# Another order of the instructions on all engine queues of a gated cross-attention and quantised feed-forward kernel

## What was changed

Only the order of calls in the queues changes (with the waits written beside them); no instruction is added or taken out, and the sizes and buffers stay. In the opening, the transposition and key projections of batch 0, the filling matmuls (spare) and the queries of batch 1 stand in other places. In the slot, score pairs 4 to 7 stand later on TensorE, the transposition of the maxima stands ahead of the last part of the output projection, and GpSimd adds the blocks of pair 5 only after the cuts of pairs 6 and 7. In the ending, all exponentials stand ahead of the first silu, and the weigh calls, gates and output projections are woven anew. The transfers' queue and VectorE's queue are ordered anew in the same stages. The core of the diff:

```diff
--- before.py
+++ after.py
@@ -387,59 +387,59 @@
                     sp.dma_start(s2[:], rows[:, 2 * I:NW * P].broadcast_to((P, H))).then_inc(f["steps_loaded"], DMA)
 
                 def opening():
+                    load_rows(1)
                     load_weights(0)
-                    load_rows(1)
                     spread_k_hi(0, 0)
                     spread_k_hi(0, 1)
-                    load_context(1)
                     spread_k_lo(0, 0)
-                    spread_k_hi(0, 2)
                     spread_k_lo(0, 1)
                     spread_k_lo(0, 2)
+                    load_context(1)
                     spread_q_hi(0, 0)
                     spread_q_lo(0, 0)
                     spread_q_hi(0, 1)
+                    spread_q_hi(0, 2)
                     spread_q_lo(0, 1)
                     spread_q_lo(0, 2)
+                    load_rows(2)
                     spread_q_lo(0, 3)
-                    load_rows(2)
-                    spread_q_hi(0, 2)
                     spread_q_hi(0, 3)
                     spread_k_lo(0, 3)
+                    spread_k_hi(0, 2)
...
@@ -693,100 +693,100 @@
                     weights(2)
 
                 def slot(b):
+                    select(b, 0)
+                    split_context(b + 2)
                     rsqrt1(b + 3)
-                    split_context(b + 2)
-                    select(b, 0)
+                    add_blocks(b, 0)
                     select(b, 1)
-                    add_blocks(b, 0)
                     add_blocks(b, 1)
                     select(b, 2)
+                    select(b, 3)
                     add_blocks(b, 2)
-                    select(b, 3)
                     add_blocks(b, 3)
+                    low_k(b + 2, 0)
                     select(b, 4)
+                    low_k(b + 2, 1)
+                    low_t(b + 3, 0)
                     add_blocks(b, 4)
-                    low_k(b + 2, 0)
-                    low_k(b + 2, 1)
                     select(b, 5)
-                    low_t(b + 3, 0)
+                    select(b, 6)
+                    low_t(b + 3, 1)
+                    select(b, 7)
                     add_blocks(b, 5)
-                    low_t(b + 3, 1)
-                    select(b, 6)
                     add_blocks(b, 6)
-                    select(b, 7)
                     add_blocks(b, 7)
-                    weights(b + 2)
                     quantise(b - 2, 0)
                     quantise(b - 2, 1)
                     rsqrt2(b - 1)
+                    weights(b + 2)
...
-                    copy_v(2, 0)
 
                 def slot(b):
+                    norm2(b - 2, 0)
                     exps(b, 0)
                     copy_v(b + 1, 1)
-                    exps(b, 1)
-                    norm2(b - 2, 0)
                     norm2(b - 2, 1)
                     high_q(b + 2, 0)
+                    exps(b, 1)
                     high_o(b - 1, 0)
+                    norm1(b + 3, 0)
+                    exps(b, 2)
+                    high_q(b + 2, 1)
+                    exps(b, 3)
+                    norm1(b + 3, 1)
                     high_o(b - 1, 1)
-                    high_q(b + 2, 1)
-                    exps(b, 2)
-                    exps(b, 3)
-                    norm1(b + 3, 0)
                     high_k(b + 2, 0)
+                    copy_k(b + 2, 0)
                     exps(b, 4)
-                    copy_k(b + 2, 0)
                     high_k(b + 2, 1)
+                    copy_k(b + 2, 1)
                     exps(b, 5)
-                    norm1(b + 3, 1)
-                    copy_k(b + 2, 1)
                     high_t(b + 3, 0)
                     copy_t(b + 3, 0)
-                    copy_u(b, 0)
                     exps(b, 6)
                     high_t(b + 3, 1)
                     copy_t(b + 3, 1)
-                    weights(b + 2)
+                    copy_u(b, 0)
                     exps(b, 7)
                     if b + 1 == B - 2:
                         copy_steps()
                     copy_rows(b + 1)
                     move_rows(b + 1)
+                    copy_u(b, 1)
+                    weights(b + 2)
                     if b + 1 == B - 2:
                         store_steps()
-                    copy_u(b, 1)
                     copy_v(b + 2, 0)
 
                 def ending():
                     exps(B - 2, 0)
+                    exps(B - 2, 1)
+                    exps(B - 2, 2)
+                    high_o(B - 3, 0)
+                    exps(B - 2, 3)
+                    high_o(B - 3, 1)
                     norm2(B - 4, 0)
-                    exps(B - 2, 1)
-                    high_o(B - 3, 0)
-                    exps(B - 2, 2)
-                    exps(B - 2, 3)
+                    norm2(B - 4, 1)
                     exps(B - 2, 4)
-                    high_o(B - 3, 1)
                     exps(B - 2, 5)
+                    exps(B - 2, 6)
+                    copy_u(B - 2, 0)
+                    exps(B - 2, 7)
                     copy_v(B - 1, 1)
-                    copy_u(B - 2, 0)
-                    norm2(B - 4, 1)
-                    exps(B - 2, 6)
-                    exps(B - 2, 7)
+                    copy_u(B - 2, 1)
                     copy_rows(B - 1)
                     move_rows(B - 1)
-                    copy_u(B - 2, 1)
                     exps(B - 1, 0)
                     exps(B - 1, 1)
-                    exps(B - 1, 2)
                     norm2(B - 3, 0)
                     norm2(B - 3, 1)
+                    exps(B - 1, 2)
+                    exps(B - 1, 3)
                     high_o(B - 2, 0)
-                    exps(B - 1, 3)
+                    high_o(B - 2, 1)
+                    exps(B - 1, 4)
+                    exps(B - 1, 5)
+                    exps(B - 1, 6)
+                    copy_u(B - 1, 0)
+                    exps(B - 1, 7)
                     silu(0, 0)
                     silu(0, 1)
-                    exps(B - 1, 4)
                     silu(0, 2)
-                    high_o(B - 2, 1)
-                    exps(B - 1, 5)
-                    exps(B - 1, 6)
-                    exps(B - 1, 7)
+                    copy_u(B - 1, 1)
                     silu(1, 0)
                     silu(1, 1)
-                    copy_u(B - 1, 0)
-                    copy_u(B - 1, 1)
                     silu(1, 2)
-                    magnify(0)
                     silu(2, 0)
                     silu(2, 1)
+                    magnify(0)
                     high_o(B - 1, 0)
                     high_o(B - 1, 1)
+                    norm2(B - 2, 0)
                     silu(2, 2)
                     silu(3, 0)
                     silu(3, 1)
-                    norm2(B - 2, 0)
+                    silu(3, 2)
                     norm2(B - 2, 1)
                     magnify(1)
                     magnify(2)
-                    silu(3, 2)
                     silu(4, 0)
                     silu(4, 1)
                     silu(4, 2)
+                    silu(5, 0)
                     magnify(3)
...
@@ -1377,20 +1377,20 @@
                     maxima(b + 1, 10)
                     maxima(b + 1, 11)
                     low_o(b - 1, 1)
-                    weigh_rows(b + 2)
                     maxima(b + 1, 12)
                     maxima(b + 1, 13)
                     step(b - 2, 1)
                     maxima(b + 1, 14)
                     maxima(b + 1, 15)
                     negate(b + 1)
-                    if b + 2 == PIECES - 1:
-                        dve.tensor_scalar(w_scale[:, W1T:NW], w_scale[:, W1T:NW], gates[:, 1:2], None,
-                                          ALU.mult).then_inc(s["gate_step"], 1)
                     residual(b - 1, 0)
                     measure(b - 1, 0)
                     residual(b - 1, 1)
                     measure(b - 1, 1)
+                    weigh_rows(b + 2)
+                    if b + 2 == PIECES - 1:
+                        dve.tensor_scalar(w_scale[:, W1T:NW], w_scale[:, W1T:NW], gates[:, 1:2], None,
+                                          ALU.mult).then_inc(s["gate_step"], 1)
                     reciprocals(b)
                     split_reciprocals(b)
 
...
@@ -1752,40 +1752,42 @@
 
                 def opening():
                     transposed(0, 0)
+                    pe.wait_ge(s["t_copied"], 1)
+                    transposed(0, 1)
                     keys(0, 0)
+                    keys(0, 1)
                     values(0, 0)
                     values(0, 1)
-                    pe.wait_ge(s["t_copied"], 1)
-                    transposed(0, 1)
-                    keys(0, 1)
                     queries(0, 0)
                     queries(0, 1)
                     pe.wait_ge(s["t_copied"], 2)
                     queries(0, 2)
                     queries(0, 3)
+                    spare(0, 3)
+                    spare(0, 3)
+                    spare(0, 9)
```

(125 more changed lines are left out.)

263 lines of the change are left out of this document (124 added, 139 removed).

## What the kernel has to compute

```
def attn(q, latent_kv, Wq, Wkv_expand, Wout):
    qp = q @ Wq.T
    k, v = split(latent_kv @ Wkv_expand.T, 2, axis=-1)
    scores = einsum('bhqd,bhkd->bhqk', heads(qp), heads(k)) / sqrt(32)
    scores = where(causal, scores, lowest)
    return merge(softmax(scores) @ heads(v)) @ Wout.T

def ffn(x, w_gate_up, w_down):          # ste: round to 127 steps of the row's largest value
    gate, up = split(ste(x) @ ste(w_gate_up).T)         # 2 x 1408 columns
    return ste(silu(gate) * up) @ ste(w_down).T

x = x + tanh(g_xattn) * attn(layernorm(x), ctx, ...)
x = x + tanh(g_ffn) * ffn(layernorm(x), ...)
```

## Where the time went without the edit

| | |
|---|---|
| median of 3 runs | 744.97 us (743.43 to 745.52) |
| the profiled execution | 743.56 us, its span in the trace 741.8 us |
| TensorE matmul busy | 705.6 us, 95% |
| VectorE busy | 628.7 us, 85% |
| GpSimd busy | 575.9 us, 78% |
| ScalarE busy | 416.5 us, 56% |

### Its profile

How to read it: one execution, slowest core, us unless ns; L and a number is a source line. 1 busy time by engine, 2 the same in 40 slices (tenths; PEclk the granted TensorE clock), 3 DMA queues, 4 the chain that set the end, 5 groups by cost and what they waited for, 6 DMA issues and landing times. The chain is left out here.

```text
span 741.8 us, 17019 instructions
## 1 busy us (share of the span) xinstructions
PE 705.6 (95%) x5376; PEld 514.4 (69%) x5401; DVE 628.7 (85%) x1900; ACT 416.5 (56%) x630; POOL 575.9 (78%) x763
## 2 busy tenths in 40 slices
PE   3999899999999999999999999879999999999996
PEld 3877788888888879889889886546544444444442
DVE  5386988898898898898898887669999999999994
ACT  5466558558567667667677555285444343443431
POOL 5459578788897797887887876576898888888884
PEclk9999999999999999999999999999999999999999
DMA  8787978778867878868877769853466565656657
GB/s 244 182 221 192 261 188 215 228 183 223 229 180 215 234 166 231 225 178 234 229 181 224 183 167 240 199 122 98 111 154 136 144 150 132 159 130 146 154 123 206
DMA packets 137983, 137.59 MB, mean 185 GB/s; under 512 B 90381, under 2 KB 99879, under 8 KB 137767
## 3 DMA queue, kind: packets, MB, share of 16 engines
q1 hardware_dynamic: 136832, 135.97, 71.6%
q10 hardware_dynamic: 1063, 0.54, 0.4%
HBM read 40.24 MB, written 25.31 MB: 88 GB/s over the span
## 5 line engine op out<-in xcount | busy, mean ns | idle before, releaser
L1222 DVE CUSTOM_DVE_ANT_0 junk<-psum,mask 128x128 f32<-128x128 f32 (+1 forms) x512 | 155.3, 354 | 43.4 <-PE psum L1621 40.1
L2075 PE MATMUL psum<-w1q,xqb 128*128 128x512 bf16 (+1 forms) x753 | 157.0, 361 | 2.1 <-DMA xqb<-xq_scratch 1.2
L924 ACT ACTIVATE prob<-psum 128x768 f32<-128x768 f32 x128 | 104.3, 815 | 74.8 <-PE psum L1714 73.4
L798 POOL TENSOR_TENSOR hidden<-hidden 128x512 f32<-128x512 f32 (+1 forms) x94 | 110.0, 1185 | 29.7 <-ACT hidden L1134 29.6
L2075 PEld LDWEIGHTS psum<-w1q,xqb 128*128 128x128 bf16 x768 | 74.3, 98 | 80.1 <-issue 2.4
L615 POOL TENSOR_SCALAR_AFFINE_SELECT prob<-prob 128x512 f32<-128x512 f32 x128 | 90.5, 712 | 36.6 <-ACT prob L924 35.7
L1139 ACT ACTIVATE hidden<-hidden,round_bias,hinv 128x1408 f32<-128x1408 f32 x31 | 48.4, 1561 | 107.6 <-DVE hinv L1539 107.6
L623 POOL TENSOR_TENSOR prob<-prob 128x256 f32<-128x256 f32 x128 | 94.1, 741 | 6.7
L2085 PE MATMUL psum<-w2q,hqT 128*128 128x512 bf16 x332 | 76.9, 379 | 0.5
L1668 PE MATMUL psum<-xT_hi,wq_hi 128*128 128x256 f32 x256 | 74.3, 290 | 2.1 <-POOL xT_lo L630 2.0
L1621 PE MATMUL psum<-heads 96*128 96x256 f32 x256 | 76.1, 333 | 0.0
(11 more groups left out here) (132 smaller groups left out, 1813.3 us busy)
## 6 DMA issues: line engine op xcount, KB each, us to landing
heads<-k_hi SPq DMA_DIRECT2D x128, 128.0 KB, 2.4
heads<-q_hi SPq DMA_DIRECT2D x128, 128.0 KB, 2.6
xln<-x_dram SPq DMA_DIRECT2D x16, 512.0 KB, 4.6
heads<-k_lo SPq DMA_DIRECT2D x64, 128.0 KB, 3.8
heads<-q_lo SPq DMA_DIRECT2D x64, 128.0 KB, 2.4
x<-x_dram SPq DMA_DIRECT2D x16, 512.0 KB, 3.7
x_scratch<-x SPq DMA_DIRECT2D x16, 512.0 KB, 4.2
x1b<-x_scratch SPq DMA_DIRECT2D x32, 256.0 KB, 3.4
```

What stands on the lines that cost most here:

```text
L798: pool.tensor_tensor(up[t % 3][:, o], gate[t % 3][:, o], up[t % 3][:, o], ALU.mult).then_inc(f["prod_done"], 1)
L924: act.activation(prob[:, g % 2, pair % 2, 0:CAUSAL // P].rearrange("p k h q -> p h k q"), psum[:, 2:4, 0:CAUSAL].rearrange("p h (k q) -> p ...
L1222: dve.tensor_tensor_reduce(junk[:, n % 2, 0:w], psum[:, h % 2, cols], m, 1.0, LOWEST, ALU.add, ALU.max, mx[:, X % 2, t, h:h + 1]).then_inc ...
L2075: last = pe.matmul(psum[:, bank, 0:w], xqb[:, t % 4, k, :], w1q[:, k, half * I + o:half * I + o + w], start=(k == 0), stop=(k == KH - 1))
```

## A guess before measuring

The prediction took TensorE to bound the kernel in the slots, with gains only where it idles. Its terms, -1.5 (opening) - 2.5 (ending) + 1.0 (slots) = -3.0 us, gave 742.0 us, range 734.5 to 750.0.

## On the chip

Faster: a run takes 0.87% less time than it did.

The changed kernel took 738.22 us (median of 5 runs, 736.86 to 740.48) beside 745.52 us (743.43 to 745.86) for the kernel before: ratio 0.9913, 95% interval 0.9887 to 0.9939, so 4.5 to 8.4 us less. The profiled execution took 738.22 us, with a span of 736.4 us against 741.8.

A forecast was written before the change was run, and what follows sets the result against it.

The forecast's parts named there:

- an opening 1.5 us shorter: First 20 us, TensorE idle 11.1 us: earlier second transposition and filling matmuls in place of a wait win 1.5 us.
- an ending 2.5 us shorter: Ending: exponentials ahead of silus win some 2.5 us of TensorE's idle time before score products; later silus give back the rest.
- slots 1.0 us longer in all: Slots: less slack after score pair 7, 2.3 us plus handovers against 2.95 us cover; 0.08 us a slot, 1 us in thirteen.
- an order can't shorten them and may lengthen them: Slots: TensorE bounds them, busy all 50.00 us from 100 to 150 us, and the same matmuls run after the change.
- sums on GpSimd that come late: Slots, after score pair 7: weigh(b, 2) needs exponential, cut and sum, 2.3 us plus handovers; counted 0.08 us a slot.
- The way to a slower kernel that the forecast named: Slots: ScalarE late to the last exponential, each weigh stalls TensorE 0.74 us, 9.6 us in all, 750.6 us; slower by over 0.3%: 0.29.

## Afterwards

### Why the prediction was right in sign and range, and wrong in its terms

The forecast was 742.0 us, from an opening 1.5 us shorter, an ending 2.5 us shorter and slots 1.0 us longer in all. The changed kernel took 738.22 beside 745.52 us. Direction and range held. In the pair of traces two of the three terms were too small by more than half: the ending gained 3.3 us more and the slots lost 2.8 us more than forecast, and that these two errors nearly cancel was luck.

TensorE's granted clock has a part in the times too. In later runs the kernel before took 739.8 to 741.6 us at a mean granted clock of 0.998 or more (five runs) and 744.4 to 749.9 us at 0.982 to 0.987 (seven runs); three runs of the changed kernel at 0.998 or more took 736.9 to 740.5 us. The clocks of the kernel before in the measured comparison are not on record, so how much of the 7.3 us is clock stays open.

**The main cause: the ending, by the table loads.** The forecast was that exponentials ahead of the silus win 2.5 us, taken from the 3.8 us in which TensorE stood waiting for an exponential, the rest being given back by silus that come later. The mechanism was right, the size was not: from a place that both programs pass to the end the changed kernel takes 286.57 against 292.33 us, 5.76 less, and the kernel before with only the ending in the new order took 738.43 beside 744.20 us. In the traces of the four kernels with the new ending this stretch takes 286.0 to 287.2 us, with the old ending on every queue 292.3 and 291.9, the latter with a granted clock of 0.59 to 0.73 from 472.5 to 477.5 us. What the step missed stands in ScalarE's timeline: in the old order the queue goes back and forth between exponential and silu, and each step costs a load of a function table of 1.28 us. The changed kernel has one such load there instead of five, and 626 instead of 630 ScalarE instructions; "no instruction is taken out", as the change was described, is true of the program's lines alone. With four loads put back into the changed kernel by two silus of one column, everything else in the new order, the time rose by 1.0%, TensorE waited 4.0 us for exponentials again, and that stretch took 294.13 us, 7.6 more. Of this the 4.0 us are the loads'; 2.2 us come from a transfer that took long and 1.4 us from a lower clock behind it. With ScalarE's ending in its old order and all other queues new the stretch took 294.87 us, at most 3.4 of it by a granted clock of 0.50 to 0.61 from 492.5 to 500 us, so the other queues' new order shows no gain without ScalarE's.

The loads do not account for all of the 5.76 us. In the kernel before, 3.5 us of TensorE's waits for exponentials and 1.0 us for the copy of the weighted values stand behind the first load, at 484.42 us. A wait of 2.44 us for the moved maxima ended at 474.08 us, ahead of it, and went by the new order of the other work; against it stand new waits for VectorE of 0.95 and 1.05 us. And 0.8 us is waiting for the rows of a feed-forward tile, 1.2 us before for a load that landed 5.4 us after its issue, and 0.4 us after. How much TensorE's order adds once the loads are gone was not measured by itself.

The Trainium skill, ScalarE: Activation LUTs, section Table sets: the hidden batching unit, has this as a rule: batch activation calls by set. Its section What ACT_TABLE_LOAD costs gives about 1283 ns for the load and 1380 ns of drain, 2.66 us for every switch. The trace agrees with the load, 1.28 us, and shows no drain of that length: an exponential ends at 484.41 us (483.62 + 0.79), the load starts at 484.42, and the silu runs from 485.71. The measurement decides: here a switch costs 1.3 us.

A difference of two traces bounds such a cost badly. The waits of TensorE that the four loads brought back were 4.0 us, the difference of the stretch 7.6 us. The rest stands 70 us behind the loads, where TensorE waits 2.6 us for the rows of a feed-forward tile; their load was issued as early beside TensorE's work as in the changed kernel (3.81 against 3.76 us behind the start of the 24 matmuls ahead), but landed 5.9 instead of 3.5 us later, and behind the wait TensorE's granted clock was 0.50. Neither is shown to follow from the loads.

**The slots.** That an order can't shorten them and may lengthen them was right: a slot takes 28.77 instead of 28.42 us, and from the first to the last of these places the changed kernel loses 3.84 us. The forecast was 1.0 us, by sums on GpSimd that come late for the third of a slot's four products of exponentials and values. That step named the wrong wait. TensorE reaches the transposition of the maxima now before VectorE has negated them:

```profile
329.12 0.40 PE L1692 MATMUL psum<-wo_lo,o_hi 128*128 128x512 f32 x1
329.72 0.40 PE L1628 MATMUL psum<-ident,nm 128*32 128x128 f32 x2 [0.20 <-DVE nm L1231]
```

The output matmuls ahead start 0.23 us apart (329.12 after 328.89), the transposition 0.60 us behind the last of them: some 0.37 us lost. Behind this wait stands a second one. VectorE measures a weight piece (weigh_rows) now right ahead of the reciprocals, so these come some 1.5 us later (1.19 + 0.17 + 0.17 us in the timeline), and their cast then runs beside GpSimd's conversion of the weights and ends 0.14 us behind it:

```profile
336.40 1.05 POOL L608 TENSOR_SCALAR wint<-wrow 128x1024 bf16<-128x1024 f32 x1 [0.33 <-ACT wrow L846]
336.46 1.13 DVE L1244 CAST rec_hi<-rec 128x256 fp32r<-128x256 f32 x1
```

With the transposition alone put back, a slot still took 28.68 us; with weigh_rows put back too, 28.40 us, and the kernel 734.92 us beside 743.51 for the kernel before. The cast, with that line back, in the same slot:

```profile
333.57 0.30 DVE L1244 CAST rec_hi<-rec 128x256 fp32r<-128x256 f32 x1
...
334.41 1.04 POOL L608 TENSOR_SCALAR wint<-wrow 128x1024 bf16<-128x1024 f32 x1
```

The late sums cost nothing that shows: they stayed late in that kernel, and its slots are as short as before. How much of the 0.28 us a slot that the second line gave back is the later place and how much the slower cast was not separated. The way to a slower kernel that the forecast named, TensorE stalled by a late sum ahead of each of these products, did not come about.

The Trainium skill, SBUF — State Buffer, section Who interferes with whom, states that a cast in a mode with two ports takes a port pair that VectorE shares with GpSimd: "Whoever issues first gets the shared pair for the whole instruction". The trace agrees in the main: the cast that starts 0.06 us behind GpSimd's conversion ends 0.14 us behind it (337.59 against 337.45 us), and one that ends 0.54 us before a conversion starts (333.87 and 334.41 us) takes 0.30 us. A cast that waited and only then ran its 0.30 us would have ended at 337.75, so by this estimate part of it overlaps. No row shows the mode of this cast, and a cast that starts first and meets a conversion was not looked at.

**The opening.** The forecast was 1.5 us, by an earlier second transposition and by filling matmuls in place of a wait. With only the opening in the new order the kernel took 742.32 beside 744.20 us, and by the interval of the ratio it gains 1.7 to 6.4 us, so the term lay just below that interval. The pair of traces shows 3.48 us, but the kernel before ran part of its opening at a granted clock of 0.79 to 0.87 (15 to 25 us), which the page's slices of 18.5 us read as full, and the changed one at 1.00. By these clocks up to 1.7 us of the 3.48 are clock, as an estimate (0.13 and 0.21 of 5 us each). Another run of the old opening at 1.00 reached the first slot's broadcast at 79.44 us, against 78.74 for the changed kernel and 80.32 with the new opening alone. Which part is order and which clock stays open.

### What to carry to other kernels

Before an order of ScalarE's queue is judged, count its table loads in the timeline: calls of exponential and silu that alternate cost a load at each step, and where another engine waits for one of them, most of the loads' length comes back as its waits (4.0 of 5.1 us here). Where a change covers several stages, take a place that both programs pass in each stage and compare the times there; a small difference at the end can hide a gain and a loss of the same size. Before a late wait in one trace is put down to the change, compare the transfer's own time and the granted clock of that stretch in both traces. When a wait is taken away, look for the next one behind it: here two waits on VectorE covered each other, and putting back the visible one alone returned a quarter of the loss.

### What was not expected of the hardware

Four table loads of 1.28 us, 5.1 us in all, brought TensorE 4.0 us of waits, though ScalarE is busy for only 56% of the span. A load of rows took 5.9 us to land where its neighbours took 2.9 to 3.7, and behind the 2.6 us that TensorE waited for it its granted clock was 0.50: 24 matmuls took 6.31 us instead of 4.92. A cast of 128 x 256 elements took 1.13 us instead of 0.30 us beside a GpSimd instruction of 1.05 us.
